# A bound on the indices of every indirect gather in a two-layer graph network, with skipping in place of an error

## What was changed

Each of the indirect DMAs gets two more arguments: a bound for its indices, the constant 12499 (the last row), and the instruction to skip an index beyond it in place of raising an error. The rows fetched, their places, the waits and the order of everything are as before.

```diff
@@ -706,7 +706,7 @@
                         for j in range(TILES - (columns and u in SHORT)):
                             nc.gpsimd.indirect_dma_start(
                                 out=g[:, u, j * D:(j + 1) * D], out_offset=None, in_=table[:, :],
-                                in_offset=bass.IndirectOffsetOnAxis(ap=idx[:, u, j:j + 1].bitcast(u32), axis=0),
+                                in_offset=bass.IndirectOffsetOnAxis(ap=idx[:, u, j:j + 1].bitcast(u32), axis=0), bounds_check=N - 1, oob_is_err=False,
                             ).then_inc(rows_in[u][j // HALF], 16)
```

## The program it belongs to

```python
# layer 0
msg  = relu(x[src] + edge_attr_32 @ We + be)
aggr = segment_sum(msg, dst, num_segments=12500)
h    = relu((x + aggr) @ W1 + b1) @ W2 + b2
h    = (h - mean(h, 0)) * rsqrt(var(h, 0) + 1e-5) * gamma + beta
x1   = layernorm(x + relu(h))
# layer 1
w    = relu(edge_attr_17 @ V1.T + c1) @ V2.T + c2
agg  = segment_sum(w * x1[src], dst, num_segments=12500)
out  = layernorm(x1 + relu(x1 @ Ws.T + bs + agg @ Wn.T + bn))
```

## Baseline

| | us |
|---|---|
| measured, median (2 runs, 3678.65 to 3679.33) | 3678.99 |
| profiled execution, its own time | 3679.29 |
| profiled execution, span of the trace | 3677.4 |
| GpSimd busy | 2746.0 (75%) |
| of that, the 2860 gathers | 2701.0 |
| TensorE matmul busy | 2745.1 (75%) |
| ScalarE / VectorE busy | 2059.9 / 2018.9 |

### One profiled run, no edit

One profiled execution on the slowest core, in us unless ns is written; L12 is line 12 of the kernel. 1 busy time (PEld: TensorE's weight loads), 2 busy tenths in 40 slices (PEclk: granted clock), 3 DMA queues, 4 the chain that ended last, 5 costly groups with the idle time before them and its releaser, 6 DMA issues.

```text
span 3677.4 us, 100342 instructions
## 1 busy us (share of the span) xinstructions
PE 2745.1 (75%) x14906; PEld 2113.2 (57%) x14907; DVE 2018.9 (55%) x17557; ACT 2059.9 (56%) x15342; POOL 2746.0 (75%) x2976
## 2 busy tenths in 40 slices
PE   6776666666666666666678888888788878878786
PEld 4444444444444444444467777776677767767675
DVE  3145555554555554555446666666666666666564
ACT  3145555555555555555456666666666666666663
POOL 7777777777777777777577777777777777777776
PEclk9889999898999999998758767868777877787777
DMA  5222222222222222222232222222222222222221
GB/s 130 54 54 54 55 55 54 55 56 55 55 54 55 56 54 55 54 55 55 68 94 55 52 52 52 56 53 52 52 56 52 52 55 53 53 52 56 51 57 43
DMA packets 191267, 209.23 MB, mean 57 GB/s; under 512 B 82188, under 2 KB 145060, under 8 KB 191212
## 3 DMA queue, kind: packets, MB, share of 16 engines
q0 software_dynamic: 91520, 140.76, 18.3%
q1 hardware_dynamic: 99692, 67.85, 6.6%
HBM read 198.67 MB, written 9.60 MB: 57 GB/s over the span
## 4 chain that ended last, share of the span: by engine, by line
POOL 57%; issue 23%; PE 8%; DVE 5%; ACT 2%; DVEq 2%; DMA 1%; SPq 1%; POOLq 1%; ACTq 1%
POOL g L707 56%; DVE xgT L479 3%; PE bank L860 2%; PE bank L847 2%; PE bank L836 1%; ACT xgT L479 1%; DVEq L475 1%; PE bank L810 1%; DMA g<-in_x_dram,idx 1%; DVE g L1468 1%; PE bank L802 1%; ACTq L475 0%; PE bank L893 0%; SPq L430 0%; PE bank L894 0%
## 5 line engine op out<-in xcount | busy, mean ns | idle before, releaser
L707 POOL DMA_INDIRECT g<-in_x_dram,idx x1436 | 1356.8, 945 | 438.7 <-issue 436.2
L707 POOL DMA_INDIRECT g<-x_rows,idx x1424 | 1344.2, 944 | 437.0 <-issue 421.7
L479 DVE COPY xgT<-spare 96x4 uint8 x15072 | 1197.6, 196 | 834.7 <-issue 833.0
L479 ACT COPY xgT<-spare 96x4 uint8 x13840 | 1384.9, 189 | 401.1 <-issue 392.3
L847 PE MATMUL bank<-V_s,hT 97*128 97x96 f32 x3136 | 556.9, 348 | 313.0 <-DVE g L1468 307.1
L860 PE MATMUL bank<-onehot,g 128*96 128x80 f32 (+1 forms) x6272 | 768.9, 291 | 4.8 <-DVE aggA L1447 4.8
L860 PEld LDWEIGHTS bank<-onehot,g 128*96 128x96 f32 x6272 | 749.0, 207 | 5.9 <-issue 5.6
L847 PEld LDWEIGHTS bank<-V_s,hT 97*128 97x128 f32 x3136 | 519.9, 256 | 369.5 <-DVE g L1468 231.1
L810 PE MATMUL bank<-g,ident 128*128 128x384 f32 (+1 forms) x784 | 374.0, 562 | 358.2 <-DMA g<-in_x_dram,idx 354.4
L1132 ACT ACTIVATE g<-bank 128x384 f32<-128x384 f32 x392 | 190.4, 486 | 613.0 <-PE bank L810 607.5
L1203 ACT ACTIVATE hT<-bank,cols 96x512 f32<-96x512 f32 x392 | 259.2, 680 | 375.3 <-PE bank L836 356.6
(11 more groups left out here) (115 smaller groups left out, 1372.8 us busy)
## 6 DMA issues: line engine op xcount, KB each, us to landing
gx<-in_x_dram SPq DMA_DIRECT2D x3344, 0.4 KB
gx<-x_rows SPq DMA_DIRECT2D x3072, 0.4 KB
ea<-in_edge_attr_dram SPq DMA_DIRECT2D x196, 128.0 KB
g<-in_x_dram,idx POOLq DMA_INDIRECT x1436
g<-x_rows,idx POOLq DMA_INDIRECT x1424
ea<-in_edge_attr_dram SPq DMA_DIRECT2D x196, 68.0 KB
shared<-in_x_dram SPq DMA_DIRECT2D x25, 187.5 KB
shared<-in_x_dram SPq DMA_DIRECT2D x12, 384.0 KB, 4.0
```

The source lines that it names most:

```text
L479: last = self.copy(xgT_bytes[:, to:to + 4], xT_bytes[:, ds(col, 4)])
L707: nc.gpsimd.indirect_dma_start(out=g[:, u, j * D:(j + 1) * D], out_offset=None, in_=table[:, :], in_offset=bass.IndirectOffsetOnAxis(ap=id ...
```

## Expected

GpSimd was taken to bound the kernel almost throughout, with 2860 gathers at 1.25 us making 3575 us of 3677.4 us. The compare's 14 to 29 us gave 3679 + 21 = 3700 us, between 3650 and 3850 us.

## Measured

Slower: a run takes 4.1% more time than it did.

| | before | after |
|---|---|---|
| measured, median of 2 runs | 3678.99 us | 3828.58 us (3828.15 to 3829.01) |
| span of the trace | 3677.4 us | 3827.1 us |

The ratio is 1.0406, with a 95% interval of 1.0383 to 1.0428: slower by 149.6 us.

The account below looks back on a forecast made before the run.

Parts of the forecast that it names:

- GpSimd bounds the kernel: Whole kernel: 2860 gathers at 1.25 us fill 3575 of 3677.4 us, so each added 10 ns a gather costs 28.6 us.
- The register instruction: Before each gather: a possible instruction handing over the bound, done while the gather before still runs, so adding no time.
- The compare: In each gather: checking 128 indices against the bound, many at once, estimated at 5 to 10 ns, 14 to 29 us in all.
- The rival: In each gather: software decides the skip index by index, adding 50 ns, 143 us in all, 3822 us; slower by over 2%: 0.36.
- The other side: In each gather: skipping takes a cheaper path than an error, saving 30 ns or more, 3593 us; faster by over 2%: 0.11.

## Afterwards

### Why the prediction was wrong

The main cause: a bound makes GpSimd work 53 ns longer on each indirect DMA (median 944 ns before, 997 ns after), there are 2860 of them, and GpSimd bounds the kernel almost throughout, so 2860 x 52.7 ns (by the means) = 150.8 us of busy time came back as 149.6 us of measured time, 3678.99 to 3828.58 us.

Point by point:

- *GpSimd bounds the kernel, and each 10 ns a gather are 28.6 us.* Right. The 150.8 us more of busy time lengthened the span by 149.7 us; the idle time before the gathers stayed (875.7 and 875.6 us). The reading that carried this was that before nearly all gathers GpSimd waited for nothing but its own issue (858.0 us), and for other engines 14.6 us in all, none of it in gaps longer than the rest.
- *The register instruction that hands over the bound is hidden, since it is done while the gather before still runs.* It is hidden, but not in that way. The trace after has 2860 moves of 29 ns, 83 us in sum, and the chain of waits even counts them with 2%. With the bound in one register that is set once the moves are gone and the kernel took 3831.83 us, a ratio of 1.0407 to the kernel before, as with the moves (1.0406). Yet 2684 of the 2860 moves start in the 0.30 us between two gathers, about 25 ns after one has ended, and each for a gather some twelve places later. The gap is as long with a move in it as without (875.6 and 875.4 us in all), and that is what hides the move.
- *The compare costs 5 to 10 ns a gather, 14 to 29 us in all.* This is the step that failed, and by it the predicted 3700 us. It measured 52.7 ns. The number had no row behind it, only the supposition that many indices are compared at once. That many indices can be compared at once says how the cost grows with the indices and nothing of what one such step costs in software. The Trainium skill (DMA: Bandwidth & Descriptors, section "SWDGE vs HWDGE vs iDMA") says that for DMAs issued from GpSimd software on its cores computes the descriptors; that agrees with this trace in that an option of the DMA shows as 53 ns of GpSimd's own busy time.
- *The rival: the skip is decided index by index, 50 ns a gather, 3822 us.* Its price was nearly exact by luck, as the 50 ns were a guess of a twentieth of a gather, and its mechanism was not what the runs show. With the gathers cut into shorter ones, the bound cost 43 ns at 32 rows, 39 at 64, 44 at 96, beside 53 at 128. Index by index it would have been about 13, 26 and 39. So most of the cost, about 40 ns, belongs to the instruction and not to its indices. In this the supposition of one step for many indices held, and its size was off. And the skip is not what costs. With the same bound and the error left on, a gather took 1010 ns and the kernel 3868.92 us (ratio 1.0508, 1.049 to 1.0525). With the skip but no bound a gather took 945 ns and the kernel 3682.3 us, as long as the kernel before beside it (3682.34 us).
- *The other side: skipping is cheaper than raising an error.* This is so, by 13 ns a gather (1010 against 997), but only between two gathers that have a bound. The kernel before had none, and the skip by itself left its gathers as they were (945 beside 944 ns), so there was nothing to save and the way to 3593 us was closed. The two arguments of the change have opposite signs: the bound costs 66 ns with the error, and the skip gives 13 of them back.

What stays open: what the 40 ns consist of (taking over the bound, the comparison, another branch of the software) can't be seen in the trace. Why 128 rows cost some 10 ns more than 96 is open too. Indices that really lie beyond the bound weren't tried; here there are none.

### What to carry to other kernels

Where GpSimd issues small indirect DMAs back to back, the kernel's time is the number of DMAs times the duration of one, so look at every option of the instruction as if it stood in an inner loop: here a bound cost 53 ns of 944, 5.6% of a gather and 4.1% of the kernel. Leave the bound out where the indices are known to be in range; where one is needed, skipping was 13 ns cheaper than an error. A step for which there is no row has no price yet, however little work it seems to do: here a quarter of the indices cost 43 ns of the 53. Put its low and its high price side by side instead of taking the low one as the forecast; and don't read the share of a queue's register moves in the chain of waits as a cost before a run without them shows it.

### What the runs showed of the hardware

- The duration of a gather hardly depends on its rows: 872 ns for 32, 908 for 64, 920 for 96 and 944 for 128 rows of 384 bytes, so 96 more rows cost 72 ns, in uneven steps of 36, 12 and 24 ns. With every gather cut in two, and the bound on in the second layer, the kernel took 7130.61 us instead of 3682.34 us. The Trainium skill (DMA: Bandwidth & Descriptors, section "Anatomy of one DMA — SWDGE (gpsimd) path") calls the generation of descriptors small and says that many can be emitted before the incremental cost shows. The 0.75 ns a row (72 ns for 96 rows) agree with its second half; the 0.87 us for which the smallest gather keeps GpSimd busy isn't small in this kernel, whose time is the sum of such stretches.
- The gap of 0.30 us between two gathers stayed the same in all forms: with and without a bound, with and without a register move in it, and at 32 to 128 rows.
- GpSimd's sequencer was about twelve gathers ahead of the engine: 1159 moves against 1147 gathers by 1500 us, and 15.9 us between the last move and the last gather. That the change of blocks, with its waits, doesn't show between the gathers fits this.
